# Attention with zero-padded 128-row tiles for the new keys' values, the new keys as a 17th page, queries split once per batch element, and a longer pipeline

### Which function is being tuned?

```python
B, S, D, HQ, HK = 32, 32, 128, 32, 8        # as the kernel runs it
L = NPP * PSIZE                             # 16 * 32 = 512
kc = k_cache[block_table].reshape(bsz, L, HK, D)
vc = v_cache[block_table].reshape(bsz, L, HK, D)
k_all = jnp.concatenate([kc, k], axis=1)    # 512 cached + 32 new keys
v_all = jnp.concatenate([vc, v], axis=1)
valid_c = jnp.arange(L)[None, :] < cache_seqlens[:, None]
valid = jnp.concatenate([valid_c, jnp.ones((bsz, seqlen), dtype=bool)], axis=1)
scores = jnp.einsum('bqhd,bkhd->bhqk', q, k_all) * SCALE
scores = jnp.where(valid[:, None, None, :], scores, -1e+30)
probs = jax.nn.softmax(scores, axis=-1)
o = jnp.einsum('bhqk,bkhd->bqhd', probs, v_all)
```

### What was edited?

The tile of the new keys' values and that of their turned probabilities get 128 partitions; rows 32 to 127 are set to zero once, and the matmul over them contracts over 128 rows. The new keys are loaded into the keys' tile as a 17th page, so that one instruction on ScalarE makes the high part of all 544 keys and one on VectorE the low part; GpSimd's share of it is gone. The queries of a batch element are split in one instruction each on ScalarE and VectorE, into memory of `xh`, during the batch element before. The rings of the key parts have four buffers; high parts are made three units ahead and low parts two; turning lags by two units and mixing by four. Loads of values start at head 4 instead of 3.

```diff
-        self.keys = [c.sb("a_kb0", [P, NPP, HK, PSIZE])]
+        self.keys = [c.sb("a_kb0", [P, NPP + 1, HK, PSIZE])]
...
-        qk = [c.sb(f"a_qk{n}", [P, GROUPS, G]) for n in range(2)]
-        vn = [c.sb(f"a_vn{n}", [S, HK * D]) for n in range(2)]
+        qk = [c.sb(f"a_qk{n}", [P, HK * G]) for n in range(2)]
+        vn = [c.sb(f"a_vn{n}", [P, HK * D]) for n in range(2)]
...
-        ptm, ptn = [c.sb(f"a_ptm{n}", [P, VCH, G]) for n in range(4)], [c.sb(f"a_ptn{n}", [S, G]) for n in range(4)]
-        kh, kl = ([c.sb(f"a_k{x}{n}", [P, KEYS], F32R) for n in range(2)] for x in ("h", "l"))
-        qh, ql = ([c.sb(f"a_q{x}{n}", [P, G], F32R) for n in range(2)] for x in ("h", "l"))
+        ptm, ptn = [c.sb(f"a_ptm{n}", [P, VCH, G]) for n in range(4)], [c.sb(f"a_ptn{n}", [P, G]) for n in range(4)]
+        kh, kl = ([c.sb(f"a_k{x}{n}", [P, KEYS], F32R) for n in range(RING)] for x in ("h", "l"))
+        qh, ql = ([g["xh"][:, 2 * part + n, :] for n in range(2)] for part in range(2))
...
-        TOP = NPP // 4
+        PAGES_ALL = NPP + 1
+        LOW_AHEAD, HIGH_AHEAD = 2, 3
+        TURN_LAG, MIX_LAG = 2, 4
+        V_FROM = HK - VCH
...
                 def load(b, s):
+                    if not early(b, 2):
+                        sp.wait_ge(scored, (b - 1) * HK)
+                    sp.dma_start(kb[s][:, NPP].rearrange("p h k -> p (h k)"),
+                                 g["qk_scr"][at(b)].rearrange("o p g r -> (o p) (g r)")[:, HK * G:]).then_inc(qk_in[s], 16)
+                    sp.dma_start(qk[s][:], g["qk_scr"][at(b)].rearrange("o p g r -> (o p) (g r)")[:, 0:HK * G]).then_inc(qk_in[s], 16)
                     if not early(b, 1):
-
-                        cache.load_keys(sp, b, s, None if early(b, 2) else lambda: sp.wait_ge(scored, (b - 1) * HK))
-                    sp.dma_start(qk[s][:], g["qk_scr"][at(b)].rearrange("o p g r -> (o p) g r")).then_inc(qk_in[s], 16)
+                        cache.load_keys(sp, b, s)
                     if not early(b, 2):
                         sp.wait_ge(mixed, (b - 1) * HK)
-                    sp.dma_start(vn[s][:], g["v_scr"][bass.ds(b * S, S), :]).then_inc(vn_in[s], 16)
+                    if early(b, 1):
+                        sp.wait_ge(v_padded, 2)
+                    sp.dma_start(vn[s][0:S, :], g["v_scr"][bass.ds(b * S, S), :]).then_inc(vn_in[s], 16)
...
-                def low_keys(n, u, i):
-
-                    v, slot, h = u % 2, u // HK, u % HK
-                    pool.wait_ge(high, n + 1)
-                    nc.gpsimd.tensor_tensor(pages(kl[v], 0, TOP), kb[slot][:, 0:TOP, h, :], f32(pages(kh[v], 0, TOP)), ALU.subtract).then_inc(low_g, 1)
...
+                for n in range(2):
+                    nc.gpsimd.memset(vn[n][:], 0.0).then_inc(v_padded, 1)
...
+                def high_keys(n, u, i):
+
+                    v, slot, h = u % RING, u // HK, u % HK
                     if h == 0:
                         act.wait_ge(k_in[slot], (i + 1) * (16 * NPP))
-                    if not early(n, 2):
-                        act.wait_ge(scored, n - 1)
-                    nc.scalar.activation(pages(kh[v], 0, NPP), kb[slot][:, :, h, :], ACT.Copy).then_inc(high, 1)
-
-                def step(n, u, i, more):
-                    if not early(n, 3):
-                        w = (u - 3) % TURN
-                        move_out(n - 3, w % 2, w // HK, w % HK)
+                        act.wait_ge(qk_in[slot], (i + 1) * 32)
+                    if not early(n, RING):
+                        act.wait_ge(scored, n - (RING - 1))
+                    nc.scalar.activation(pages(kh[v], 0, PAGES_ALL), kb[slot][:, :, h, :], ACT.Copy).then_inc(high, 1)
+
+                def high_queries(b, s, i):
+
+                    act.wait_ge(qk_in[s], (i + 1) * 32)
+                    if not early(b, 2):
+                        act.wait_ge(scored, (b - 1) * HK)
+                    nc.scalar.activation(qh[s], qk[s][:], ACT.Copy).then_inc(q_high, 1)
+
+                def step(n, u, i):
+                    s, h = u // HK, u % HK
                     act.wait_ge(shifted, n + 1)
                     if not early(n, 2):
                         act.wait_ge(normed, n - 1)
                     v = u % 2
                     nc.scalar.activation(pr[v][:], sm[v][:], ACT.Exp, bias=mx[:, v:v + 1], scale=-1.0,
                                          accum_out=den[:, v:v + 1]).then_inc(exped, 1)
-                    if not early(n, 1):
-                        move_main(n - 1, (u - 1) % 4)
-                    if more:
-                        high_parts(*ahead(n, u, i, 2))
-
-                for n in range(2):
-                    high_parts(n, n, 0)
+                    if not early(n, MIX_LAG):
+                        w = (u - MIX_LAG) % TURN
+                        move_out(n - MIX_LAG, w % 2, w // HK, w % HK)
+                    if not early(n, TURN_LAG):
+                        move_main(n - TURN_LAG, (u - TURN_LAG) % 4)
+                    if exists(n, HIGH_AHEAD):
+                        high_keys(*ahead(n, u, i, HIGH_AHEAD))
+                    if h == 2 and exists(n, HK):
+                        high_queries(i * 2 + (s + 1), 1 - s, i + s)
...
-                    nc.vector.tensor_copy(ptn[q][:], tpn[:, q % 2, :]).then_inc(moved_n, 1)
+                    nc.vector.tensor_copy(ptn[q][0:S, :], tpn[:, q % 2, :]).then_inc(moved_n, 1)
...
-                    v, slot, h = u % 2, u // HK, u % HK
+                    v, slot, h = u % RING, u // HK, u % HK
                     dve.wait_ge(high, n + 1)
-                    nc.vector.tensor_tensor(pages(kl[v], TOP, NPP), kb[slot][:, TOP:, h, :], f32(pages(kh[v], TOP, NPP)), ALU.subtract).then_inc(low, 1)
-
-                def queries_and_new(n, u, i):
-                    h, slot = u % HK, u // HK
-                    return u % 2, qk[slot][:, h, :], qk[slot][:, HK + h // REP, (h % REP) * S:(h % REP + 1) * S]
-
-                def small_highs(n, u, i):
-
-                    v, queries, new = queries_and_new(n, u, i)
-                    if u % HK == 0:
-                        dve.wait_ge(qk_in[u // HK], (i + 1) * 16)
-                    nc.vector.tensor_copy(qh[v][:], queries)
-                    nc.vector.tensor_copy(kh[v][:, CACHE:KEYS], new).then_inc(small_high, 1)
-
-                def small_lows(n, u, i):
-                    v, queries, new = queries_and_new(n, u, i)
-                    dve.wait_ge(small_high, n + 1)
-                    nc.vector.tensor_tensor(ql[v][:], queries, f32(qh[v][:]), ALU.subtract)
-                    nc.vector.tensor_tensor(kl[v][:, CACHE:KEYS], new, f32(kh[v][:, CACHE:KEYS]), ALU.subtract).then_inc(small_low, 1)
-
-                def step(n, u, i, more):
+                    nc.vector.tensor_tensor(pages(kl[v], 0, PAGES_ALL), kb[slot][:, :, h, :], f32(pages(kh[v], 0, PAGES_ALL)), ALU.subtract).then_inc(low, 1)
+
+                def low_queries(b, s):
+
+                    dve.wait_ge(q_high, b + 1)
+                    nc.vector.tensor_tensor(ql[s], qk[s][:], f32(qh[s]), ALU.subtract).then_inc(q_low, 1)
...
-                    if not final(n):
-                        low_keys(*ahead(n, u, i, 1))
-                    if more:
-                        small_highs(*ahead(n, u, i, 2))
+                    if exists(n, LOW_AHEAD):
+                        low_keys(*ahead(n, u, i, LOW_AHEAD))
                     if next_batch and h == 5:
                         make_mask(i * 2 + (s + 1), 1 - s)
                     dve.wait_ge(exped, n + 1)
                     if not early(n, 2):
                         dve.wait_ge(normed, n - 1)
                     nc.vector.reciprocal(rc[:, v:v + 1], den[:, v:v + 1]).then_inc(inverse, 1)
-                    if more:
-                        small_lows(*ahead(n, u, i, 2))
-                    if not early(n, 1):
-                        move_new(n - 1, (u - 1) % 4)
+                    if not early(n, TURN_LAG):
+                        move_new(n - TURN_LAG, (u - TURN_LAG) % 4)
                     if next_batch and h == 4:
                         take_length(i * 2 + (s + 1), 1 - s)
-
+                    if next_batch and h == 3:
+                        low_queries(i * 2 + (s + 1), 1 - s)
+
+                for q in range(4):
+                    nc.vector.memset(ptn[q][:], 0.0).then_inc(p_padded, 1)
...
                 def score(n, u, s, h, i):
-                    v = u % 2
+                    v, r = u % 2, u % RING
                     pe.wait_ge(low, n + 1)
-                    pe.wait_ge(small_low, n + 1)
-                    pe.wait_ge(low_g, n + 1)
+                    if h == 0:
+                        pe.wait_ge(q_low, i * 2 + s + 1)
                     if not early(n, 2):
                         pe.wait_ge(shifted, n - 1)
+                    queries = slice(h * G, (h + 1) * G)
                     for keys in (slice(0, HALF - FRONT), slice(HALF - FRONT, KEYS)):
```

(154 more changed lines are left out.)

### Where does the old version spend its time?

One profiled execution on the slowest core, in us unless ns is written; L12 is line 12 of the kernel. 1 busy time (PEld: TensorE's weight loads), 2 busy tenths in 40 slices (PEclk: granted clock), 3 DMA queues, 4 the chain that ended last, 5 costly groups with the idle time before them and its releaser, 6 DMA issues. The chain is left out here.

```text
span 1899.6 us, 35160 instructions
## 1 busy us (share of the span) xinstructions
PE 1697.2 (89%) x9858; PEld 1433.4 (75%) x9858; DVE 1216.2 (64%) x3717; ACT 814.6 (43%) x1772; POOL 797.9 (42%) x936
## 2 busy tenths in 40 slices
PE   0789895999999799999999999999699984769988
PEld 0778774888887698999999999989588852548767
DVE  7244534999991588878778888878345433744673
ACT  1111113554553577777777777777211122522110
POOL 1022124555661366666666666666232215641000
PEclk9899997999999899999999999999799996969999
DMA  3611064343343677777777777776254436930112
GB/s 105 201 49 62 28 205 136 125 128 124 125 128 112 202 237 243 245 252 255 250 257 236 244 244 253 253 245 207 82 158 151 141 140 246 344 118 0 67 44 94
DMA packets 217599, 319.99 MB, mean 168 GB/s; under 512 B 20195, under 2 KB 160131, under 8 KB 215236
## 3 DMA queue, kind: packets, MB, share of 16 engines
q1 hardware_dynamic: 196628, 244.02, 39.4%
q0 software_dynamic: 20912, 75.25, 12.3%
HBM read 265.11 MB, written 54.08 MB: 168 GB/s over the span
## 5 line engine op out<-in xcount | busy, mean ns | idle before, releaser
L1203 POOL TENSOR_SCALAR a_pn<-a_pr,a_rc 128x544 f32<-128x544 f32 x256 | 183.8, 718 | 248.0 <-DVE a_rc L1326 247.8
L1378 PE MATMUL a_oo<-a_ptm,a_vb 128*128 128x128 f32 x2048 | 270.3, 275 | 0.9 <-ACT a_ob L1229 0.9
L1378 PEld LDWEIGHTS a_oo<-a_ptm,a_vb 128*128 128x128 f32 x2048 | 253.5, 191 | 1.3 <-issue 1.2
L1248 ACT ACTIVATE a_pr<-a_sm,a_mx 128x544 f32<-128x544 f32 x256 | 189.7, 741 | 11.0 <-DVE a_mx L1315 10.9
L1315 DVE CUSTOM_DVE_ANT_0 a_sm<-a_sc,a_mask 128x544 f32<-128x544 f32 x256 | 182.8, 714 | 12.4 <-issue 7.4
L114 PE MATMUL a_sc<-a_kh,a_qh 128*128 128x256 f32 (+1 forms) x512 | 170.5, 333 | 13.2 <-DVE a_kl L1285 13.2
L1285 DVE TENSOR_TENSOR a_kl<-a_kb,a_kh 128x384 fp32r<-128x384 f32 x256 | 171.8, 671 | 0.0
L1364 PE MATMUL a_tpm<-ident_sb,a_pn 128*128 128x128 f32 x1024 | 169.0, 288 | 2.8 <-POOL a_pn L1203 2.8
L114 PE MATMUL q_acc<-q_wh,xh 128*128 128x512 f32 x384 | 159.4, 415 | 9.7 <-POOL q_wl L895 9.2
L1238 ACT ACTIVATE a_kh<-a_kb 128x512 fp32r<-128x512 f32 x256 | 160.2, 626 | 2.6 <-PEq L859 2.6
L1091 POOL DMA_INDIRECT a_vb<-in_v_rows,a_vidx x128 | 147.9, 1155 | 24.9 <-issue 20.6
(11 more groups left out here) (294 smaller groups left out, 4013.4 us busy)
## 6 DMA issues: line engine op xcount, KB each, us to landing
a_kb<-in_kT_pages SPq DMA_DIRECT2D x512, 128.0 KB, 3.6
qk_scr<-q_st SPq DMA_DIRECT2D x80, 256.0 KB, 2.3
a_qk<-qk_scr SPq DMA_DIRECT2D x32, 640.0 KB, 6.6
gu_raw<-in_w_gu SPq DMA_DIRECT2D x33, 512.0 KB, 3.6
o_scr<-a_ob SPq DMA_DIRECT2D x32, 512.0 KB, 6.5
wo_o<-o_scr SPq DMA_DIRECT2D x8, 2048.0 KB, 8.5
e_raw<-in_w_e SPq DMA_DIRECT2D x30, 512.0 KB, 6.2
q_raw<-in_w_qkv SPq DMA_DIRECT2D x12, 1024.0 KB, 5.3
```

What stands on the lines that cost most here:

```text
L1203: nc.gpsimd.tensor_scalar(pn[v][:], pr[v][:], rc[:, v:v + 1], 1.0, ALU.mult, ALU.mult).then_inc(normed, 1)
L1248: nc.scalar.activation(pr[v][:], sm[v][:], ACT.Exp, bias=mx[:, v:v + 1], scale=-1.0, accum_out=den[:, v:v + 1]).then_inc(exped, 1)
L1378: nc.tensor.matmul(oo[:, v, :], vb[s][:, j, h * D:(h + 1) * D], ptm[u % 4][:, j, :], start=j == 0, stop=False)
```

### How fast was the old version?

| | before |
|---|---|
| median time (1892.35 to 1897.6, 3 runs) | 1895.33 us |
| the profiled execution: time, span | 1901.29 us, 1899.6 us |
| TensorE (PE) busy over the span | 1697.2 us (89%) |
| VectorE (DVE) busy | 1216.2 us (64%) |
| ScalarE (ACT) busy | 814.6 us (43%) |
| GpSimd (POOL) busy | 797.9 us (42%) |
| from 1000 to 1100 us: PE, DVE, ACT, POOL busy | 100.0, 80.7, 72.8, 65.1 us |
| from 1000 to 1100 us: granted clock, DMA share, GB/s | 1.00, 0.76, 247 |

### Faster or slower?

Change in run time: -3.2%.

The changed kernel took 1834.97 us (1830.56 to 1836.65, 4 runs) against 1896.46 us (1892.35 to 1897.76) of the kernel before it in the same comparison: ratio 0.9676, 95% interval 0.9652 to 0.9699, 61.5 us less.

What follows compares the result with a forecast made beforehand. TensorE was taken to bound the attention stage. From 1895.3 us: minus 42 for padding, plus 5 for query bursts, plus 4 for start and end, about 1862 us; range 1850 to 1881.

Steps and rivals of the forecast that it cites:

- the start and the end: Attention stage: three key conversions and the queries first, padding memsets, and a fourth lagging unit cost about 4 us once.
- TensorE bounds the stage: Attention stage: TensorE sets the pace without recorded gaps, 2.75 us per unit, 704 us in 256 units.
- the short passes waste its time: Two passes over the 32-row new values hold TensorE 0.41 us, though the probabilities the transposes read ended earlier.
- the term: Padding the two new-value passes: 0.25 us instead of 0.41, 0.16 us per unit, 41 to 42 us in all.
- the bursts of the queries: Batch-wise query splits, about 1.8 us VectorE, 1.2 us ScalarE; longer lag hides them; 0 to 0.3 us per batch element, about 5.
- the forecast's case for a slower kernel: Query burst or late key pages stall TensorE 1.6 us or more per batch element: 51 us, 1904 us; slower 0.06.
- the loads fit: Key pages take 8.3 us to issue, wanted after five shorter units, 12.9 us instead of 16.5; just fits.
- the other engines keep up on average: VectorE and ScalarE, query parts included, both stay below 2.4 us per unit on average.
- VectorE's low part: Low part of the keys grows from 384 to 544 columns, from 0.67 to about 0.95 us.

### Why was the prediction right in its direction and too small?

**The main cause.** TensorE's unit fell from 2.755 to 2.415 us, 0.34 us in each of 256 units, because its last mixing matmul no longer uses a tile lower than the array. With this matmul put back to 32 rows in the changed kernel, and nothing else undone, the unit was 2.76 us again and the kernel took 1891.59 us instead of 1834.97, against 1897.43 for the kernel before beside it. The 0.34 us make 87 us in 256 units; new stalls, mostly one of 1.05 us per batch element that is told below, took 29 of them back, and the start and the end of the stage gave about 4. With the padding put alone into the kernel before, its time fell from 1897.43 to 1861.43 us.

**Right: TensorE bounds the stage and the short passes waste its time.** The forecast read from the timeline that the two 32-row passes hold TensorE for 0.41 us while their data are long ready. Padding removed this with no cost of its own: the 128-row passes start 0.22 us ahead of the next group. The Trainium skill, "TensorE: Matmul & The Clock Gate", section "LDWEIGHTS (loading the stationary operand)", says that a weight load takes as long for 32 rows as for 128; the trace agrees within 5%, with 183 ns on average for the 32-row loads before and 192 ns for the padded ones.

**Wrong: the term was sized 0.16 us per unit, and it was 0.34.** The forecast expected 0.25 us for the two padded passes instead of the 0.41 us of the short ones. It took 0.12 us as the distance of ordinary passes, by dividing by eight the 0.99 us from the first of the eight passes over the cached values to the short ones. But the 0.99 us already held a part of the cost: TensorE was held up before the short tile as well as after it. The real distance of such passes is 0.11 us (0.89 us for eight). The stall is 0.10 us ahead of the short passes, 0.19 in them and behind them, and 0.05 in the transposes after. So the forecast left out the 0.10 and the 0.05 us and took 0.03 us too little for the short pair itself. The recorded duration of the group of eight would have told: 1.05 us in both kernels, so seven equal distances and one pass of 0.275 give 0.11 us, and the short pair should have started at 0.89, not 0.99. The term should have been 87 us instead of 42. The weight loads show where the stall lies: on the way into the short tile and out of it the load starts together with its matmul, around the padded one each starts 0.11 us ahead. With 64 rows in place of 32 the kernel took 1892.74 us, so the cost does not go with the number of rows. The second of the two short passes, which follows one of its own height, lasted 0.27 us and had its load 0.11 us ahead, as full-height passes do, where the first took 0.37 us; that points to the change of height and not to each short pass, though no run tried a longer row of them. The Trainium skill, "TensorEngine Tiling (Array Packing)", section "Key Properties", says "Mode switching requires drain"; the trace agrees for the height of the tile, with 0.34 us for one short pair and the way back, and does not show it for the width: the narrow transposition of 128x32, told below, costs nothing extra.

**Wrong: the bursts of the queries were allowed 5 us, and they cost about 31.** The forecast named the two instructions that split the queries of a batch element, allowed 0 to 0.3 us per batch element and left it to the longer lag to hide them. It does not, since one short loop is left in spite of it: TensorE's mixing waits until ScalarE has copied out the result before, and that copy now stands behind the exponential of the newest scores. The ScalarE instruction of 1.06 us and the VectorE one of 1.20 us each pass through that loop, and TensorE loses 1.05 us per batch element. With each cut into four pieces the kernel took 1804.03 us, 31 us less than the changed kernel's 1834.97. The same danger at 1.6 us per batch element was the forecast's case for a slower kernel; it came at two thirds of that, while the gain from the padding was twice the forecast's. The 1904 us named for that case leave out the 4 us of start and end that the main sum has; with them it is 1908.

**Wrong in sign, small: the start and the end.** 4 us were added for the longer prologue and the fourth lagging unit. The first mixing came 2.3 us sooner than before, the first step after it lost 1.8, and the end was 1.5 us shorter.

**Right: the loads fit, and the other engines keep up on average.** TensorE never waited for key pages in the steady part, though the DMA share rose from 0.76 to 0.81. The forecast of VectorE's low part was too high: 0.95 us for 544 columns, measured 0.72. It scaled up 0.67 us for 384 columns, which held a delay from GpSimd's subtraction beside it (0.55 us without, as told below). The rest of the change, the longer pipeline and the moved work, is worth little by itself (5.8 us, with the short rows put back) and much with the padding: 36.0 us from the padding alone, 61.5 from both. Alone, the padding leaves TensorE waiting for VectorE's low part of the next unit's keys, which could not start before the scores of this one were taken; the average step was then 2.63 us. The errors offset in part: 45 us more from the padding (87 for 42), about 26 less from the bursts (31 for 5) and about 6 more from the start and the end make 25 of the 27 us between the forecast 1862 and the measured 1834.97.

### What carries over to other kernels?

Where, as here, one matmul in a full-height stream contracts over 32 or 64 rows, pad it with zeros to 128 and count the whole excursion, also the delay ahead of it; to size it, compare the distances with those of a group that has no short tile beside it. When TensorE becomes faster, check each wait again with the shorter unit: work moved from every unit into one instruction per eight has to fit the shortest loop, and not the average, so cut it into pieces.

### What was not expected of the hardware?

A tile of 128 rows and 32 columns in the same stream costs nothing that shows: from the narrow transpose (L1372 at 1003.16 us, 128*32) to the second pass of the scores (1003.39 us) it is 0.23 us, two ordinary distances. Only the lower tile stalled the array.

VectorE's subtraction took 674 ns on average for 384 columns in the kernel before, and 720 ns for 544 columns in the changed one, where GpSimd has no part of it. The kernel before shows both cases for the same 384 columns. Usually GpSimd's part of the same subtraction (448 ns for 128 columns) ran beside it, and it mostly took 0.68 to 0.72 us. Here GpSimd's part had ended first, and it took 0.55 us:

```profile
1031.31 0.44 POOL L1187 TENSOR_TENSOR a_kl<-a_kb,a_kh 128x128 fp32r<-128x128 f32 x1
...
1031.94 0.55 DVE L1285 TENSOR_TENSOR a_kl<-a_kb,a_kh 128x384 fp32r<-128x384 f32 x1
```

It was so in all 13 subtractions from 700 to 1280 us with no GpSimd instruction beside them (552 to 555 ns). The reverse was seen as well: GpSimd's division took 1.69 to 1.71 us instead of the usual 0.72 in all 27 cases in that stretch of the changed kernel in which VectorE's instruction of 1,024 columns ran beside it. It is not any work of GpSimd that slows VectorE: the 544 columns took 0.72 us with GpSimd's issue of the value loads (L1091) beside them as without. Which instructions slow each other beyond these pairs, no run here tried.
